# The rank-30 product h = x U of a conditioned two-layer kernel: from split fp32r products on the whole array to native fp32 products in four column groups

## The chip, the cores and the metric

One core of one Trainium2 chip. The metric is the device time of one execution in microseconds (us); smaller is better. The kernel before was run three times: 331.62, 333.56 and 333.42 us, median 333.42 us. Of one execution, 331.55 us long, a profile was taken.

## What is computed

For 16 sequences of 512 tokens with 512 channels (fp32), and a condition vector of 256 numbers for each sequence:

```python
# layer 0: a low-rank residual, K = 30
U = (mu @ W_dec + b_dec).reshape(B, 513, 30)      # one U for each sequence
x = x + x @ (U[:, :512] @ V) + U[:, 512] @ V      # here as h = x U + u_last, then h V
# layer 1: a modulated product
xm = x * styles                                   # per sequence and input channel
y = (xm @ weight.T) * dcoefs
x = x + clip(y + bias, -256, 256)
```

The result has to hold to fp32. TensorE's fast 4-byte type here is fp32r, which keeps fewer bits of an operand, so each fp32 operand is split into a high and a low part, and a product is a sum of products of parts.

## The kernel before

The program is written out engine by engine, with semaphores by hand; each engine takes its instructions in the order in which the code names them, so the order of the code is the schedule. After a setup (weights turned and split, U of all 16 sequences made from W_dec, styles and dcoefs), sequences are handled one after the other. Sequence 0 is handled in the setup, sequence 1 in a section of its own, sequences 2 to 15 in a loop `step(turn, half)` (`run_steps`), two to a turn, with the last two written out behind it.

TensorE (PE) in one step, for the present sequence and for the next (`nxt`):

- `main_tile` 0 to 3, one for each 128 tokens: 12 products of 128x512 into one PSUM bank, three (L829, L830, L831) for each of four channel blocks c: xm_hi w_hi, xm_hi w_lo and xm_lo w_hi. `main_tile` t waits for `y_scaled` of the tile two before, since the two banks `y_ps` alternate.
- within tile 0, `rank_tile` 2 and 3 (L814): h V for a 128-token tile, with tokens as rows, in `r_ps` and `h_ps` alternately, read by VectorE.
- after tile 0, `transpose_x` (L779): 16 transposes of the next x into the four banks `xt_ps`.
- after tile 1, `product_h` (L797): h = x U for the next sequence, eight 128x512 fp32r products into the bank `h_ps`, x_hi and x_lo for each c. The stationary operand `u_stat` holds U in four groups of 32 columns, three times high and once low, so that h stands in groups 0 to 2 of the rows of `h_ps` and the low part's share in group 3.
- after tile 2, `add_rank` (L806): h V is added to the transposed x in `xt_ps`, four products, then `rank_tile` 0 and 1, and then tile 3.

ScalarE (ACT), for the next sequence: `split_xt` (L305) rounds the transposed x to `xt_hi`, four instructions; `stack_h` (L313) copies `h_ps` with the bias u_last to `h_stack`; `split_x1` (L321) makes xm_hi; `prepare` (L328, L331) makes `u_stat` and `tab` of a later sequence.

VectorE (DVE), in a row: `make_x1` 2 and 3 (L472), `clip` 3 of the sequence before (L491), `scale_y` 0 (L485), `split_xt` (L435: xt_lo = xt - xt_hi, four), `clip` 0, `scale_y` 1, `stack_h` (L444: the low part of h into rows 64 to 95 of `h_stack`), `clip` 1, `scale_y` 2, `split_x1` (L453: xm_lo, four), `make_x1` 0 and 1 of the next, `clip` 2, `scale_y` 3, `u_low` (L462: the low part of U).

GpSimd (POOL) adds the bias to y (L683) and y to x (L690). SyncE (SP) issues all large transfers: x in, dcoefs in, x out.

In the setup W_dec is multiplied by `make_u` (L743): native fp32 products with a stationary operand of 32 columns, each channel block t at its own quarter of the array (`tile_position=(0, t * BG)`, BG = 32).

Of the kernel before, what the change touches and what calls it, by code (L numbers as in the profile page):

```python
# [28 lines left out]
def build(nc, x, cond, w_dec, b_dec, v_mat, weight, bias, affine_w, affine_b, out):  # L29
# [4 lines left out]
    GR = P // 4  # L34
    CLAMP = 256.0
# [18 lines left out]
    with ctx:  # L54
# [22 lines left out]
        u_stat = [sb(f"u_stat{n}", [P, CT, 4, GR], fp32r) for n in range(2)]  # L77
# [19 lines left out]
        xt_hi = sb("xt_hi", [P, CT, S], fp32r)  # L97
        xt_lo = sb("xt_lo", [P, CT, S], fp32r)
# [14 lines left out]
        early_hi, early_lo = xm_hi[1], xm_lo[1]  # L113
# [36 lines left out]
        tab_ready = sem("tab_ready")  # L150
        u_hi_done = sem("u_hi_done")
        u_stat_ready = sem("u_stat_ready")
        xt_done = sem("xt_done")
        xt_hi_done = sem("xt_hi_done")
        xt_lo_done = sem("xt_lo_done")
        h_done = sem("h_done")
        h_hi_done = sem("h_hi_done")
        h_stacked = sem("h_stacked")
# [39 lines left out]
        def _(eng):  # L198
# [77 lines left out]
        def _(eng):  # L276
# [23 lines left out]
            def split_xt(turn, half, tiles=range(CT), hi=xt_hi):  # L300
                b = 2 * turn + half
                for c in tiles:

                    eng.wait_ge(xt_done, CT * b + c + 1)
                    eng.activation(hi[:, c, :], xt_ps[:, c, :], ACT.Identity).then_inc(xt_hi_done, 1)  # L305

            def stack_h(turn, half, nth=None, stack=h_stack[:, :], bank=h_ps):
# [16 lines left out]
            def prepare(turn, half):  # L324
# [50 lines left out]
            split_xt(0, 1, range(2), early_hi)  # L375
# [3 lines left out]
            split_xt(0, 1, range(2, CT), early_hi)  # L379
# [19 lines left out]
            def step(turn, half, seen, last=False):  # L399
# [3 lines left out]
                split_xt(*nxt)  # L403
# [10 lines left out]
        def _(eng):  # L414
# [15 lines left out]
            def split_xt(turn, half, tiles=range(CT), hi=xt_hi, lo=xt_lo):  # L430
                b = 2 * turn + half
                for c in tiles:

                    eng.wait_ge(xt_hi_done, CT * b + c + 1)
                    eng.tensor_tensor(lo[:, c, :], xt_ps[:, c, :], hi[:, c, :].bitcast(fp32),  # L435
                                      ALU.subtract).then_inc(xt_lo_done, 1)

            def stack_h(turn, half, nth=None, stack=h_stack, bank=h_ps):
# [17 lines left out]

            def u_low(turn, half, nth=None):
                b = 2 * turn + half
                nth = b if nth is None else nth

                eng.wait_ge(u_hi_done, nth + 1)
                eng.tensor_tensor(u_stat[half][:, :, 3, :], u_all[:, b, :, :], u_stat[half][:, :, 0, :].bitcast(fp32),  # L462
                                  ALU.subtract).then_inc(u_stat_ready, 1)
# [30 lines left out]
            split_xt(0, 0)  # L494
# [23 lines left out]
            eng.wait_ge(bdec_last_loaded, 16 * 3)  # L518
# [17 lines left out]
            for n, k0 in enumerate(range(0, K, KB)):  # L536
# [63 lines left out]
            u_low(1, 1)  # L600
# [16 lines left out]
            def step(turn, half, seen, last=False):  # L617
# [6 lines left out]
                if not last:  # L624
                    split_xt(*nxt)
# [20 lines left out]
                if not (isinstance(turn, int) and turn == B // 2 - 1):  # L646
                    u_low(turn + 1, half)
# [16 lines left out]
        def _(eng):  # L664
# [12 lines left out]
            eng.tensor_copy(dec_last4[:, :, 0:3, 0:K],  # L677
                            dec_last[:, :, :].unsqueeze(2).broadcast_to([P, MT, 3, K])).then_inc(last_ready, 1)
# [47 lines left out]
        def _(eng):  # L726
# [58 lines left out]
            def product_h(turn, half, seen, nth=None, parts=(xt_hi, xt_lo), bank=h_ps):  # L785
# [222 lines left out]
```

## Time and profile before

| | us |
|---|---|
| runs of the kernel before, median (lowest to highest) | 333.42 (331.62 to 333.56) |
| the profiled execution | 331.55 |
| its span, first to last instruction | 329.6 |
| PE busy | 305.3 |
| DVE busy | 236.1 |
| POOL busy | 167.0 |
| ACT busy | 111.2 |

PE is a matrix product's row, PEld that of loading its stationary operand, which overlaps PE. Products are pipelined: a record of one 128x512 product is 0.40 us long, but the next begins about 0.23 us after it began, so what counts is the distance from start to start. A native fp32 product stands in the trace as two records with a load each. "us, us" in a timeline are the start from the span's begin, and the time from the first start to the last end of the instructions merged in that row.

### The profile page before, as it was taken

What the parts mean: (1) busy time and instruction counts of PE and PEld (TensorE: products, weight loads), DVE (VectorE), ACT (ScalarE), POOL (GpSimd) and SP (SyncE); (2) the same over time, 40 slices, a digit from 0 to 9 for tenths busy, and PEclk for the clock granted to TensorE, in tenths of its full rate; (3) what the DMA queues carried; (4) which work ended last, traced back from release to release, by engine and by line L of the source; (5) the groups of instructions that cost most, each with busy time, mean ns of one, the idle gap of its engine ahead of it and who ended that gap; (6) DMA issues with size and microseconds to landing.
All of it is one profiled execution on the core that took longest, in us unless ns stands there. A gap on an engine that the chain in (4) does not pass through costs nothing.

```text
span 329.6 us, 4694 instructions
## 1 busy us (share of the span) xinstructions
PE 305.3 (93%) x1521; PEld 239.1 (73%) x1521; DVE 236.1 (72%) x388; ACT 111.2 (34%) x213; POOL 167.0 (51%) x140
## 2 busy tenths in 40 slices
PE   1869998788899999999999999999999999999992
PEld 1734554656677888888788888888888888888881
DVE  0329500999689988777778787878787878787886
ACT  1626412364042333333333333333333333332300
POOL 4000000759637675757474747474747474747440
PEclk9979999999799999999999999999999999999998
DMA  6999999510513535344434353435353635262133
GB/s 177 391 314 389 386 393 366 212 35 1 195 60 111 189 129 162 129 154 127 156 129 153 126 157 127 158 121 166 114 173 107 179 102 184 92 196 87 73 136 118
DMA packets 30236, 55.82 MB, mean 169 GB/s; under 512 B 2167, under 2 KB 11147, under 8 KB 30227
## 3 DMA queue, kind: packets, MB, share of 16 engines
q1 hardware_dynamic: 29947, 55.67, 49.8%
q10 hardware_dynamic: 280, 0.03, 0.2%
q8 instruction: 5, 0.08, 0.1%
q14 instruction: 4, 0.03, 0.0%
HBM read 38.89 MB, written 16.81 MB: 169 GB/s over the span
## 4 chain that ended last, share of the span: by engine, by line
PE 81%; DMA 8%; DVE 6%; issue 1%; POOL 1%; SPq 1%; ACT 1%; DVEq 0%
PE y_ps L829 16%; PE y_ps L831 16%; PE y_ps L830 16%; PE h_ps L797 8%; PE xt_ps L779 8%; DMA dec<-in_L_cond_W_dec_dram 8%; PE xt_ps L806 4%; PE y_ps L743 3%; PE h_ps L814 2%; PE r_ps L814 2%; DVE y L604 1%; PE r_ps L847 1%; PE xt_ps L829 1%; PE xt_ps L830 1%; PE xt_ps L831 1%
## 5 line engine op out<-in xcount | busy, mean ns | idle before, releaser
L683 POOL TENSOR_TENSOR y<-y,bias_all 128x512 f32<-128x512 f32 x60 | 77.9, 1300 | 90.4 <-DVE y L485 90.4
L829 PE MATMUL y_ps<-w_hi,xm_hi 128*128 128x512 f32 x236 | 95.2, 403 | 3.1 <-DVE y L485 2.2
L831 PE MATMUL y_ps<-w_hi,xm_lo 128*128 128x512 f32 x236 | 93.8, 397 | 0.0
L830 PE MATMUL y_ps<-w_lo,xm_hi 128*128 128x512 f32 x236 | 93.7, 397 | 0.0
L690 POOL TENSOR_TENSOR x<-x,y 128x512 f32<-128x512 f32 x60 | 77.9, 1300 | 0.4 <-DVE y L491 0.4
L829 PEld LDWEIGHTS y_ps<-w_hi,xm_hi 128*128 128x128 f32 x236 | 44.7, 189 | 14.7 <-DVE y L485 2.6
L305 ACT ACTIVATE xt_hi<-xt_ps 128x512 fp32r<-128x512 f32 x60 | 31.2, 604 | 67.3 <-PE xt_ps L779 67.2
L831 PEld LDWEIGHTS y_ps<-w_hi,xm_lo 128*128 128x128 f32 x236 | 44.7, 189 | 10.7
L830 PEld LDWEIGHTS y_ps<-w_lo,xm_hi 128*128 128x128 f32 x236 | 44.7, 189 | 9.8
L485 DVE TENSOR_TENSOR y<-y_ps,d_all 128x512 f32<-128x512 f32 x59 | 40.2, 682 | 10.4 <-PE y_ps L831 10.3
L321 ACT ACTIVATE xm_hi<-xt_ps,tab 128x512 fp32r<-128x512 f32 x60 | 36.5, 688 | 32.4 <-PE xt_ps L806 32.4
L453 DVE SCALAR_TENSOR_TENSOR xm_lo<-xt_ps,tab,xm_hi 128x512 fp32r<-128x512 f32 x60 | 41.2, 744 | 3.4 <-ACT xm_hi L321 3.4
L435 DVE TENSOR_TENSOR xt_lo<-xt_ps,xt_hi 128x512 fp32r<-128x512 f32 x60 | 37.2, 675 | 7.0 <-ACT xt_hi L305 7.0
L491 DVE TENSOR_SCALAR y<-y 128x512 f32<-128x512 f32 x60 | 36.1, 604 | 0.8 <-POOL y L683 0.4
L707 POOL TENSOR_TENSOR y<-y,d_all 128x512 f32<-128x512 f32 x4 | 5.0, 1276 | 51.9 <-DMA d_all<-d_dram 51.9
L313 ACT ACTIVATE h_stack<-h_ps,tab 128x512 fp32r<-128x512 f32 x14 | 9.6, 688 | 61.4 <-PE h_ps L797 61.4
L779 PE MATMUL xt_ps<-ident,x_in 128*128 128x128 f32 x240 | 28.8, 273 | 0.0
L779 PEld LDWEIGHTS xt_ps<-ident,x_in 128*128 128x128 f32 x240 | 27.1, 141 | 2.0
L444 DVE SCALAR_TENSOR_TENSOR h_stack<-h_ps,tab,h_stack 32x512 fp32r<-32x512 f32 x14 | 10.5, 748 | 24.8 <-ACT h_stack L313 24.8
L472 DVE TENSOR_TENSOR x<-r_ps,x_in 128x512 f32<-128x512 f32 x30 | 20.5, 685 | 6.6 <-PE r_ps L814 6.6
L472 DVE TENSOR_TENSOR x<-h_ps,x_in 128x512 f32<-128x512 f32 x30 | 20.5, 685 | 3.2 <-PE h_ps L814 3.2
L797 PE MATMUL h_ps<-xt_hi,u_stat 128*128 128x512 f32 x56 | 22.2, 397 | 0.0
(132 smaller groups left out, 313.1 us busy)
## 6 DMA issues: line engine op xcount, KB each, us to landing
x_in<-in_x_dram SPq DMA_DIRECT2D x15, 1024.0 KB, 7.6
out_dram<-x SPq DMA_DIRECT2D x15, 1024.0 KB, 5.1
dec<-in_L_cond_W_dec_dram SPq DMA_DIRECT2D x14, 1020.0 KB, 12.4
d_all<-d_dram SPq DMA_DIRECT2D x16, 256.0 KB, 3.2
dec<-in_L_cond_W_dec_dram SPq DMA_DIRECT2D x2, 540.0 KB, 9.8
x_in<-in_L_cond_weight_dram SPq DMA_DIRECT2D x1, 1024.0 KB, 8.3
x<-in_x_dram SPq DMA_DIRECT2D x1, 1024.0 KB, 10.5
out_dram<-x SPq DMA_DIRECT2D x3, 256.0 KB, 2.0
```

The costliest lines, as they stand in the source:

```text
L321: eng.activation(xm_hi[half][:, c, :], xt_ps[:, c, :], ACT.Identity, scale=tab[half][:, S0 + c:S0 + c + 1]).then_inc(xm_hi_done, 1)
L435: eng.tensor_tensor(lo[:, c, :], xt_ps[:, c, :], hi[:, c, :].bitcast(fp32), ALU.subtract).then_inc(xt_lo_done, 1)
L453: eng.scalar_tensor_tensor(xm_lo[half][:, c, :], xt_ps[:, c, :], tab[half][:, S0 + c:S0 + c + 1], xm_hi[half][:, c, :].bitcast(fp32), ALU. ...
L472: eng.tensor_tensor(x1[half][:, t, :], rank_ps[t % 2][:, :], x_in[half][:, t, :], ALU.add)\
L485: eng.tensor_tensor(y[:, t, :], y_ps[t % 2][:, :], d_all[half][:, :], ALU.mult)\
L683: eng.tensor_tensor(y[:, t, :], y[:, t, :], bias_all[:, :], ALU.add).then_inc(biased, 1)
L690: eng.tensor_tensor(x1[half][:, t, :], x1[half][:, t, :], y[:, t, :], ALU.add).then_inc(out_ready, 1)
L779: last = eng.matmul(xt_ps[:, c, t * P:(t + 1) * P], (source or x_in[half])[:, t, c * P:(c + 1) * P], ident[:, :], is_transpose=True, start ...
L797: last = eng.matmul(bank[:, :], u_c, parts[part][:, c, :], start=c == 0 and part == 0, stop=c == CT - 1 and part == 1)
L829: eng.matmul(bank, xm_hi[half][:, c, toks], w_hi[:, c, :], start=c == 0, stop=False)
L830: eng.matmul(bank, xm_hi[half][:, c, toks], w_lo[:, c, :], start=False, stop=False)
L831: last = eng.matmul(bank, xm_lo[half][:, c, toks], w_hi[:, c, :], start=False, stop=c == CT - 1)
```

## The change

h = x U is made from x and U as they are, in native fp32, with no split of either. The stationary operand is `u_now` (128x32 per channel block); for each c four products are issued, one for each quarter of the array's columns, and quarter g takes the 128 tokens of tile g. `h_ps` then holds, in its first 128 columns, the tokens of tile g in rows 32g to 32g+31. ACT copies the four quarters, each with the bias, side by side to rows 0 to 31 of `h_stack`, and then these rows in one more copy to rows 32 to 63; DVE makes the low part in rows 64 to 95 with four subtractions. The products with `v_stat` take the first 96 rows of the stack instead of 128. On PE the product moves from behind main tile 1 into it, behind its channel block 1. xt_lo, `u_stat` and `u_low` go, and DVE's `stack_h` now stands before `scale_y` 1 instead of behind it. In the section for sequence 1 the product stays where it was.

```diff
-        u_stat = [sb(f"u_stat{n}", [P, CT, 4, GR], fp32r) for n in range(2)]
+        u_now = [sb(f"u_now{n}", [P, CT, GR]) for n in range(2)]
...
-        xt_hi = sb("xt_hi", [P, CT, S], fp32r)
-        xt_lo = sb("xt_lo", [P, CT, S], fp32r)
+        xt = [sb(f"xt{n}", [P, CT, S]) for n in range(2)]
...
-            def stack_h(turn, half, nth=None, stack=h_stack[:, :], bank=h_ps):
+            def stack_h(turn, half, nth=None, stack=h_stack, bank=h_ps):
...
-                eng.wait_ge(tab_ready, nth + 1)
+                eng.wait_ge(u_ready, nth + 1)
                 eng.wait_ge(h_done, nth + 1)
-                eng.activation(stack, bank[:, :], ACT.Identity, bias=tab[half][:, U0:U0 + 1])\
-                    .then_inc(h_hi_done, 1)
+                for g in range(4):
+                    quarter, toks = slice(g * GR, (g + 1) * GR), slice(g * P, (g + 1) * P)
+                    eng.activation(stack[0:GR, toks], bank[quarter, 0:P], ACT.Identity,
+                                   bias=tab[half][quarter, U0:U0 + 1]).then_inc(h_hi_done, 1)
+                eng.wait_ge(h_hi_done, 4 * (nth + 1))
+                eng.activation(stack[GR:2 * GR, :], stack[0:GR, :].bitcast(fp32), ACT.Identity).then_inc(h_copied, 1)
...
-                eng.activation(u_stat[half][:, :, 0:3, :],
-                               u_all[:, b, :, :].unsqueeze(2).broadcast_to([P, CT, 3, GR]), ACT.Identity)\
-                    .then_inc(u_hi_done, 1)
-                eng.activation(tab[half][:, :], tab_all[:, b, :], ACT.Identity).then_inc(tab_ready, 1)
+                eng.activation(u_now[half][:, :, :], u_all[:, b, :, :], ACT.Identity)
+                eng.activation(tab[half][:, :], tab_all[:, b, :], ACT.Identity).then_inc(u_ready, 1)
...
-                lo = slice(2 * GR, 3 * GR)
-                eng.wait_ge(h_hi_done, nth + 1)
-                eng.scalar_tensor_tensor(stack[lo, :], bank[lo, :], tab[half][lo, U0:U0 + 1],
-                                         stack[lo, :].bitcast(fp32), ALU.add, ALU.subtract)\
-                    .then_inc(h_stacked, 1)
+                for g in range(4):
+                    quarter, toks = slice(g * GR, (g + 1) * GR), slice(g * P, (g + 1) * P)
+                    eng.wait_ge(h_hi_done, 4 * nth + g + 1)
+                    last = eng.scalar_tensor_tensor(stack[2 * GR:3 * GR, toks], bank[quarter, 0:P],
+                                                    tab[half][quarter, U0:U0 + 1], stack[0:GR, toks].bitcast(fp32),
+                                                    ALU.add, ALU.subtract)
+                last.then_inc(h_stacked, 1)
...
-                if n == 4:
-                    split_xt(0, 1, range(1), early_hi, early_lo)
-            split_xt(0, 1, range(1, 2), early_hi, early_lo)
-            u_low(0, 1, 0)
-            split_xt(0, 1, range(2, CT), early_hi, early_lo)
-            u_low(0, 0, 1)
...
-                if not last:
-                    split_xt(*nxt)
...
-                scale_y(turn, half, 1, seen)
                 if not last:
                     stack_h(*nxt)
+                scale_y(turn, half, 1, seen)
...
-                eng.wait_ge(u_stat_ready, (b if nth is None else nth) + 1)
+                eng.wait_ge(u_ready, (b if nth is None else nth) + 1)
...
                 for c in range(CT):
-                    u_c = u_stat[half][:, c, :, :].rearrange("p g k -> p (g k)")
-                    for part, parted in enumerate((xt_hi_done, xt_lo_done)):
-
-                        eng.wait_ge(parted, CT * b + c + 1)
-                        last = eng.matmul(bank[:, :], u_c, parts[part][:, c, :], start=c == 0 and part == 0,
-                                          stop=c == CT - 1 and part == 1)
+
+                    eng.wait_ge(xt_kept, CT * b + c + 1)
+                    for g in range(4):
+                        last = eng.matmul(bank[g * GR:(g + 1) * GR, 0:P], u_now[half][:, c, :],
+                                          xt[half][:, c, g * P:(g + 1) * P], start=c == 0, stop=c == CT - 1,
+                                          tile_position=(0, g * GR))
                 last.then_inc(h_done, 1)
...
+                eng.wait_ge(h_copied, (b if nth is None else nth) + 1)
                 eng.wait_ge(h_stacked, (b if nth is None else nth) + 1)
...
-                main_tile(turn, half, 1, seen)
-                if not last:
-                    product_h(*nxt, seen + 1)
+                main_tile(turn, half, 1, seen,
+                          between=lambda c: product_h(*nxt, seen + 1) if c == 1 and not last else None)
```

On PE, in the step of the loop that handles an odd sequence, the end of main tile 1 and the product stand like this before (h_ps is the bank for h, L829 to L831 are the main tile's products of one channel block):

```order
L829 MATMUL y_ps<-w_hi,xm_hi 128x512
L830 MATMUL y_ps<-w_lo,xm_hi 128x512
L831 MATMUL y_ps<-w_hi,xm_lo 128x512
L788 ISA
L791 REGISTER_ALU
L796 REGISTER_ALU
L797 MATMUL h_ps<-xt_hi,u_stat 128x512
L797 MATMUL h_ps<-xt_lo,u_stat 128x512
L796 REGISTER_ALU
L797 MATMUL h_ps<-xt_hi,u_stat 128x512
L797 MATMUL h_ps<-xt_lo,u_stat 128x512
```

and like this in the changed kernel, where the lines are numbered anew (L802 to L804 are the main tile's, L767 the product):

```order
L802 MATMUL y_ps<-w_hi,xm_hi 128x512
L803 MATMUL y_ps<-w_lo,xm_hi 128x512
L804 MATMUL y_ps<-w_hi,xm_lo 128x512
L759 ISA
L762 REGISTER_ALU
L765 REGISTER_ALU
L767 MATMUL h_ps<-xt,u_now 32x128 x4
L765 REGISTER_ALU
L767 MATMUL h_ps<-xt,u_now 32x128 x4
L765 REGISTER_ALU
L767 MATMUL h_ps<-xt,u_now 32x128 x4
```

Eight products of 128x512 have become sixteen of 32x128, and they stand six main products earlier: channel blocks 2 and 3 of main tile 1 now follow them.

On DVE, at the start of a loop step, the row before is (L485 scales y, L491 clips):

```order
L485 TENSOR_TENSOR y<-y_ps,d_all 128x512
L434 ISA
L435 TENSOR_TENSOR xt_lo<-xt_ps,xt_hi 128x512
L434 REGISTER_ALU
L435 TENSOR_TENSOR xt_lo<-xt_ps,xt_hi 128x512
L434 REGISTER_ALU
L435 TENSOR_TENSOR xt_lo<-xt_ps,xt_hi 128x512
L434 REGISTER_ALU
L435 TENSOR_TENSOR xt_lo<-xt_ps,xt_hi 128x512
L491 TENSOR_SCALAR y<-y 128x512
```

and in the changed kernel (L470 scales y, L476 clips, L436 makes the low part of h):

```order
L470 TENSOR_TENSOR y<-y_ps,d_all 128x512
L476 TENSOR_SCALAR y<-y 128x512
L435 ISA
L436 SCALAR_TENSOR_TENSOR h_stack<-h_ps,tab,h_stack 32x128
L435 REGISTER_ALU
L436 SCALAR_TENSOR_TENSOR h_stack<-h_ps,tab,h_stack 32x128
L435 REGISTER_ALU
L436 SCALAR_TENSOR_TENSOR h_stack<-h_ps,tab,h_stack 32x128
```

The four 128x512 subtractions are gone, and the low part of h, now four short instructions, has moved ahead of the scaling of tile 1.

## Rows read from the trace of the kernel before

**Rows 1.** The page's busy times by engine, and the chain that ended last.
```profile
PE 305.3 (93%) x1521; PEld 239.1 (73%) x1521; DVE 236.1 (72%) x388; ACT 111.2 (34%) x213; POOL 167.0 (51%) x140
PE 81%; DMA 8%; DVE 6%; issue 1%; POOL 1%; SPq 1%; ACT 1%; DVEq 0%
```

**Rows 2.** Windows: the stretch, its length, busy time of each engine, PE's granted clock, DMA.
```profile
57.00:71.00 14.00, 10.81 (x66) 8.97 (x66) 12.29 (x18) 5.82 (x13) 10.08 (x8) 1.00 0.46 163
71.00:84.00 13.00, 10.54 (x52) 8.35 (x53) 12.54 (x18) 6.54 (x13) 10.71 (x9) 1.00 0.01 2
84.00:88.50 4.50, 4.50 (x14) 3.53 (x13) 4.13 (x9) 0.00 (x0) 1.84 (x2) 0.62 0.64 235
...
100.00:180.00 80.00, 80.00 (x378) 65.23 (x377) 65.49 (x108) 26.93 (x53) 49.30 (x39) 1.00 0.44 146
180.00:196.65 16.65, 16.65 (x81) 13.73 (x80) 12.96 (x23) 5.68 (x11) 10.16 (x8) 1.00 0.44 142
```

**Rows 3.** Timeline of one step, 181 to 198 us: start, length, engine, line.
```profile
182.06 2.07 ACT L305 ACTIVATE xt_hi<-xt_ps 128x512 fp32r<-128x512 f32 x4 [4.74 <-PE xt_ps L779]
...
184.56 0.40 PE L829 MATMUL y_ps<-w_hi,xm_hi 128*128 128x512 f32 x1
...
185.94 0.40 PE L797 MATMUL h_ps<-xt_hi,u_stat 128*128 128x512 f32 x1
...
187.80 0.40 PE L829 MATMUL y_ps<-w_hi,xm_hi 128*128 128x512 f32 x1
...
188.78 0.75 DVE L444 SCALAR_TENSOR_TENSOR h_stack<-h_ps,tab,h_stack 32x512 fp32r<-32x512 f32 x1 [1.81 <-ACT h_stack L313]
...
190.60 1.09 PE L806 MATMUL xt_ps<-h_stack,v_stat 128*128 128x512 f32 x4
```

**Rows 4.** Groups by line: busy us, mean ns | idle before.
```profile
L313 ACT ACTIVATE h_stack<-h_ps,tab 128x512 fp32r<-128x512 f32 x14 | 9.6, 688 | 61.4 <-PE h_ps L797 61.4
L529 DVE SCALAR_TENSOR_TENSOR vt_lo<-r_ps,tab_all,vt_hi 128x128 fp32r<-128x128 f32 x4 | 1.1, 344 | 0.3 <-ACT vt_hi L363 0.3
L363 ACT ACTIVATE vt_hi<-r_ps,tab_all 128x128 fp32r<-128x128 f32 x4 | 1.1, 368 | 1.8 <-PE r_ps L866 1.8
L435 DVE TENSOR_TENSOR xt_lo<-xt_ps,xt_hi 128x512 fp32r<-128x512 f32 x60 | 37.2, 675 | 7.0 <-ACT xt_hi L305 7.0
```

**Rows 5.** Timeline of PE and PEld around W_dec's products (L743), four column groups.
```profile
28.10 0.16 PEld L743 LDWEIGHTS y_ps<-dec,cond_t 128*32 128x32 f32 x8
28.10 0.64 PE L743 MATMUL y_ps<-dec,cond_t 128*32 128x510 f32 x4
28.55 0.61 PE L743 MATMUL y_ps<-dec,cond_t 128*32 128x510 f32 x4
29.41 0.61 PE L743 MATMUL y_ps<-dec,cond_t 128*32 128x510 f32 x4
29.95 0.50 PE L829 MATMUL xt_ps<-w_hi,xm_hi 128*128 128x512 f32 x1
30.28 0.39 PE L830 MATMUL xt_ps<-w_lo,xm_hi 128*128 128x512 f32 x1
...
32.61 0.40 PE L831 MATMUL xt_ps<-w_hi,xm_lo 128*128 128x512 f32 x1
32.94 0.64 PE L743 MATMUL y_ps<-dec,cond_t 128*32 128x510 f32 x4
```

**Rows 6.** Timeline: the densest stretch of products on the whole array.
```profile
181.42 1.91 PE L779 MATMUL xt_ps<-ident,x_in 128*128 128x128 f32 x16
```

**Rows 7.** Timeline, 60 to 84 us: PE, DVE and POOL between setup and loop.
```profile
64.80 0.47 PE L797 MATMUL r_ps<-xm_hi,u_stat 128*128 128x512 f32 x1 [2.09 <-issue]
65.82 1.42 DVE L462 TENSOR_TENSOR u_stat<-u_all,u_stat 128x128 fp32r<-128x128 f32 x1
71.31 0.48 PE L829 MATMUL y_ps<-w_hi,xm_hi 128*128 128x512 f32 x1 [0.97 <-DVE xm_lo L453]
83.46 0.50 PE L829 MATMUL y_ps<-w_hi,xm_hi 128*128 128x512 f32 x1 [2.15 <-DVE y L485]
```

More of the change, by code:

```diff
@@ L34, in build @@
     GR = P // 4
+    RANKS = 3 * GR
     CLAMP = 256.0
@@ L111, in build @@
             .rearrange("p (t c) -> p t c", t=NT)
-        early_hi, early_lo = xm_hi[1], xm_lo[1]
         affine_rows = y[:, 0:MT, :].rearrange("p a (t m) -> p (a t) m", m=MU)
@@ L149, in build @@
         u_kept = sem("u_kept")
-        tab_ready = sem("tab_ready")
-        u_hi_done = sem("u_hi_done")
-        u_stat_ready = sem("u_stat_ready")
+        u_ready = sem("u_ready")
         xt_done = sem("xt_done")
-        xt_hi_done = sem("xt_hi_done")
-        xt_lo_done = sem("xt_lo_done")
+        xt_kept = sem("xt_kept")
         h_done = sem("h_done")
         h_hi_done = sem("h_hi_done")
+        h_copied = sem("h_copied")
         h_stacked = sem("h_stacked")
@@ L298, in _, with keep_xt @@
                 eng.activation(w_sq[:, c, :], xt_ps[:, c, :], ACT.Square).then_inc(setup_act, 1)
-            def split_xt(turn, half, tiles=range(CT), hi=xt_hi):
+            def keep_xt(turn, half, tiles=range(CT)):
                 b = 2 * turn + half
@@ L374, in _ @@
                 keep_rows(q)
-            split_xt(0, 1, range(2), early_hi)
+            keep_xt(0, 1, range(2))
             eng.wait_ge(u_kept, U_BANKS)
             prepare(0, 1)
-            split_xt(0, 1, range(2, CT), early_hi)
+            keep_xt(0, 1, range(2, CT))
             prepare(0, 0)
@@ L455, in split_x1 @@
                         .then_inc(xm_lo_done, 1)
[L457 to L463, printed above, removed]
             def make_x1(turn, half, t, seen):
@@ L645, in step @@
                     scale_y(turn, half, 3, seen)
-                if not (isinstance(turn, int) and turn == B // 2 - 1):
-                    u_low(turn + 1, half)
                 if last:
@@ L783, in transpose_x, with product_h @@
                     last.then_inc(xt_done, 1)
-            def product_h(turn, half, seen, nth=None, parts=(xt_hi, xt_lo), bank=h_ps):
+            def product_h(turn, half, seen, nth=None, bank=h_ps):
                 b = 2 * turn + half
-                eng.wait_ge(u_stat_ready, (b if nth is None else nth) + 1)
+                eng.wait_ge(u_ready, (b if nth is None else nth) + 1)
                 if seen >= 1:
@@ L792, in product_h @@
                 for c in range(CT):
-                    u_c = u_stat[half][:, c, :, :].rearrange("p g k -> p (g k)")
-                    for part, parted in enumerate((xt_hi_done, xt_lo_done)):
-                        eng.wait_ge(parted, CT * b + c + 1)
-                        last = eng.matmul(bank[:, :], u_c, parts[part][:, c, :], start=c == 0 and part == 0,
-                                          stop=c == CT - 1 and part == 1)
+                    eng.wait_ge(xt_kept, CT * b + c + 1)
+                    for g in range(4):
+                        last = eng.matmul(bank[g * GR:(g + 1) * GR, 0:P], u_now[half][:, c, :],
+                                          xt[half][:, c, g * P:(g + 1) * P], start=c == 0, stop=c == CT - 1,
+                                          tile_position=(0, g * GR))
                 last.then_inc(h_done, 1)
@@ L802, in add_rank, with rank_tile @@
                 b = 2 * turn + half
+                eng.wait_ge(h_copied, (b if nth is None else nth) + 1)
                 eng.wait_ge(h_stacked, (b if nth is None else nth) + 1)
                 for c in range(CT):
-                    eng.matmul(xt_ps[:, c, :], v_stat[:, c * P:(c + 1) * P], h_stack[:, :], start=False,
+                    eng.matmul(xt_ps[:, c, :], v_stat[0:RANKS, c * P:(c + 1) * P], h_stack[0:RANKS, :], start=False,
                                stop=True, skip_group_check=True).then_inc(x1_done, 1)
-            def rank_tile(turn, half, t, stack=h_stack[:, :], freed=False):
+            def rank_tile(turn, half, t, stack=h_stack, freed=False):
                 b = 2 * turn + half
@@ L813, in rank_tile @@
                     eng.wait_ge(x1_made, NT * b + t - 1)
-                eng.matmul(rank_ps[t % 2][:, :], stack[:, t * P:(t + 1) * P], v_stat[:, :], start=True, stop=True)\
+                eng.matmul(rank_ps[t % 2][:, :], stack[0:RANKS, t * P:(t + 1) * P], v_stat[0:RANKS, :], start=True,
+                           stop=True)\
                     .then_inc(rank_done, 1)
@@ L909, in _ @@
             eng.wait_ge(u_kept, U_BANKS)
-            product_h(0, 1, 0, 0, (early_hi, early_lo), bank=r_ps)
+            product_h(0, 1, 0, 0, bank=r_ps)
             product_h(0, 0, 0, 1, bank=y_ps[1])
@@ L916, in first_in_tile_0 @@
                 if c == 0:
+                    eng.wait_ge(h_copied, 2)
                     eng.wait_ge(h_stacked, 2)
@@ L920, in first_in_tile_0 @@
                     rank_tile(0, 0, 1, first_h)
-                eng.matmul(xt_ps[:, c, :], first_h[:, c * P:(c + 1) * P], va_stat[:, :], start=True, stop=True)\
+                eng.matmul(xt_ps[:, c, :], first_h[0:RANKS, c * P:(c + 1) * P], va_stat[0:RANKS, :], start=True,
+                           stop=True)\
                     .then_inc(first_y_done, 1)
```

25 lines of the change are left out of this document (7 added, 18 removed).

## The prediction

> **What bounds the kernel now.** I read the shares by engine and the chain first. PE is busy 305.3 of the 329.6 us of the span, and it is 81% of the chain that ended last [rows 1]. Then the windows: in the one step from 180.00 to 196.65 PE is busy all 16.65 us, VectorE 12.96 and POOL about 10.2, at the full granted clock [rows 2]. So in the loop nothing is waited for, and the time is PE's count of products times the distance from one start to the next. A PE microsecond taken out of a step shortens the step by as much, as long as no other engine fills up. The timeline of that step gives the places [rows 3]: product_h begins at 185.94, main tile 2 behind it at 187.80, and the products that need its result (add_rank, L806) at 190.60. The product costs 187.80 - 185.94 = 1.86 us, eight starts 0.233 us apart, 14 times in the loop and in the section of sequence 1 (L313 reads its bank 14 times [rows 4]), and two more times in the setup.
>
> Between setup and loop PE is not the bound: in 57 to 71 us it is busy 10.81 of 14 and DVE 12.29, in 71 to 84 us 10.54 of 13 and DVE 12.54 [rows 2]. Before 57 us the loads of W_dec set the pace (DMA is 8% of the chain [rows 1]), and the change leaves them alone but for one tiny transfer: nothing there. The last sequence has no product_h: nothing at the end.
>
> **The new product on PE.** The trace has the same kind of instruction, W_dec's products L743: native fp32, 32 stationary columns, four quarters of the array. Each stands as two records. At 28.10 four begin at once, the next four at 28.55, and the last four of the 16 at 29.41, two sets after that [rows 5]: one set of four takes (29.41 - 28.55)/2 = 0.43 us at 510 columns, so the quarters run side by side, and one record streams a column in 0.84 ns. Native fp32 needs two records, so four quarters together take 0.43 x 2 for one channel block at 510 columns. The new product has 128 columns: 0.43 x 128/510 = 0.107 us a set. Four channel blocks of two records are 8 sets, 0.86 us.
>
> Whether the loads keep up: eight loads of L743 issued from 28.10 on are all over in 0.16 us [rows 5], and one alone lasts about 0.11, so they overlap; and the transposes, 16 records each with a full 128-column load of its own, are over in 1.91 us, 0.12 a record at most [rows 6]. A quarter of the width should load in less. I add 0.02 us for the first load, which stands open: from 28.10 to 28.55 is that much more than 0.43.
>
> **The change of shape on PE.** Around the quarters there is a price. Into them: the last product on the whole array starts at 32.61, its successor of the other shape at 32.94, which is 0.33 us instead of 0.233: 0.10. Out of them: the last set starts at 29.41 and is through at 29.84; the main product starts at 29.95: 0.11. The one behind it comes 0.33 us later (30.28) instead of 0.233: 0.10 [rows 5]. Together 0.31 us. Before, product_h stood among products of its own kind and paid none of it.
>
> So a new product costs 0.86 + 0.02 + 0.31 = 1.19 us, against 1.86: 0.67 us less, and 14 times that is 9.4 us. The ends: if a load of 0.11 us is hidden behind nothing, a set takes 0.215 and the product 8 x 0.215 + 0.33 = 2.05, a loss of 0.19 each time, 2.7 in all; if the change of shape cost nothing, the product is 0.88 and the gain 13.7. I take 9.4, since three of its four prices are read from the same kind of instruction on the same chip, and only the 128 columns are new.
>
> The Trainium skill ("TensorE: Matmul & The Clock Gate", section "Wait — 56ns, not 53.3ns?") speaks against this: it says that, with one way of decoding, the sequencer spends about 62 ns on each matmul, and that this binds once the array's own work is shorter. By that figure, as an estimate from that page, the 32 records would need 1.98 us and with 0.33 for the shape 2.3, so that each product would lose 0.45 us and the 14 some 6.3. The trace agrees only so far as it has no case that contradicts it for long; the four L743 records and eight loads that start as one at 28.10 show that a short burst goes faster.
>
> **Operands and result.** The product's x must be kept by ACT: L305 starts at 182.06 and has all four in 2.07 us, at 184.13 [rows 3]; the product now starts after six main products, at 184.56 + 0.10. That fits by about 0.5 us, and the subtraction L435 that had to follow before is gone. For the result: the product ends near 184.66 + 0.88 = 185.54. Before, the copy L313 began at 188.78 - 0.69 = 188.1, 0.3 behind the product's end [rows 3, 4]. ACT's four copies of 32x128 cost like L363, four in 1.1 us of busy time, since they overlap [rows 4]. The copy to rows 32 to 63 is as long as L313, 0.69, and waits for its predecessor, an estimated 0.1. Together 0.3 + 1.1 + 0.1 + 0.69 = 2.2, so 187.7. DVE's four subtractions are like L529, 0.344 each [rows 4], and end about 0.4 behind the fourth copy, at 187.3. add_rank comes after the other six main products and tile 2: 184.66 + 1.09 + 18 x 0.233 = 189.94. Slack 2.2 us. Even at 0.69 for each small copy (L313's full price) ACT is done 1.7 us later, and it still fits. What queues on DVE behind the waiting subtractions is scale_y 1, which needs the end of main tile 1 (about 187.2) anyhow, and main tile 3 needs it only after 190.
>
> DVE loses four L435 (0.675 each, less in a row [rows 4]) and L462, about 2.8 us, and gets some 1.1 for L444's 0.75: it goes from 12.96 to some 10.5 us of a step that becomes 15.98. POOL's 10.2 fits. ACT gets about 1.2 us more and has 11 idle. x_in is loaded ahead by a sequence. So no other engine takes over, and the DVE relief is worth nothing in the loop. 96 rows instead of 128 in the products with v_stat change no distance (the columns set it): nothing; no row has 96 rows, and at one more change of shape into and out of each of three groups (0.31 each) it would cost 0.93 a step, which would eat the gain; I take nothing, since they stay on the array's full width.
>
> **Once, before the loop.** Here DVE is late: the two products of the setup wait for xm_lo's subtractions and for L462, which ran 1.42 us on DVE (65.82), and the main tile starts at 71.31 [rows 7]. Without L435 and L462 the two products can follow ACT alone: about 63.0 and 64.5 us, add_rank at 66.5 after ACT's five copies, the main tile near 68.5. But ACT then has a second stack of five copies (1.9 us against 0.69) ahead of the next xm_hi, so that channel block 1 gains some 2 us and not 2.8. What comes behind is a chain of ACT copies, POOL and DVE up to 83.46, where PE had waited 2.15 us [rows 7]; DVE stays full there. I take 1.5 us of gain; ends 0 and 2.8. In the section of sequence 1 add_rank stands only nine products (2.1 us) behind product_h, and the stack needs the 2.2 from above: I take 0.1 us of wait, once.
>
> PE's granted clock means 0.62 in the window 84.0 to 88.5 us and 1.00 around it [rows 2], after PE had waited. PE will still wait there, so I leave it; were this stretch of the lower level, 1.2 GHz, to go, 0.38 x 4.5 = 1.7 us more would be won, and a second one would cost as much.
>
> **The sum.** 331.55 - 9.4 - 1.5 + 0.1 = 320.8; I say 321.0 us. The profiled execution is 1.95 longer than its span, and this is carried over. It is 1.9 under the median of the three runs (333.42) and equal to the lowest. I hold to the profiled one; if the higher value is the usual one, the new time is up to 2 us higher, which the range takes in.
>
> **The rivals.**
> - *The sequencer can't feed short products* (slower). No row shows PE sustaining starts closer than 0.107 us a record; the new product wants 32 records and 32 loads in 0.86 us, 27 ns a record. If 0.107 is a floor of issue and, say, only 16 of them are queued ahead, half the product streams in 0.43 and 16 records take 1.71: with 0.33 that is 2.47 us, a loss of 0.61 each, 8.5 in all: 331.55 + 8.5 - 1.4 = 339. It decides from (1.86 - 0.33)/32 = 48 ns a record on. For it: the missing row. Against: the bursts at 28.10 [rows 5]. The page of the Trainium skill named above gives such a floor. 8%.
> - *The quarters don't run side by side at 128 columns* (slower). 16 products of 2 x 0.107 are 3.4 us, with 0.33 3.75: 1.89 x 14 = 26.5, so 357. Against: four starts at once in rows 5. 3%.
> - *Loads in the open*, 2.05 us a product: 331.55 + 2.7 - 1.4 = 333. Nearly no change. For it: short products hide less. Against: rows 6. 5%.
> - *A smaller gain*: 96-row products or a late stack take 0.2 to 0.5 us of each step back: 324 to 328. For it: 0.5 us of slack for x, and a stack that is never seen in the trace. 9%.
> - The forecast, 318 to 324: 75%.
>
> **Chances.** A measurement tells about 1% of this kernel from no change, 3.3 us. Faster by over 1%: the forecast and the smaller gain, 84%. Within 1%: 5%. Slower: 11%. The likeliest alone is 318 to 324; the range goes from 317, where the clock's stretch and more of the head are won, to 328.
>
> **What would show it.** Right: in the loop PE without idle time and a period of 15.98 us instead of 16.65; L767's first start to the next main product's about 1.1 us, sets of four 0.107 apart, the change of shape 0.1 on each of three places. h_stack's last copy some 2 us ahead of add_rank. DVE near 10.5 of 16 us. The first main tile of sequence 1 near 68.5 us. Wrong: PE waiting for ACT at L767 or for h_copied at L778; sets further apart than 0.19 us, where the gain is gone; a 0.3 us gap at L778 or L786, which would be the 96 rows.

## The result, and the profile after

The changed kernel takes 335.25 us (median of 11 runs, 334.09 to 338.78), the kernel before, in the same comparison, 333.11 us (median of 11, 331.62 to 334.63). The ratio is 1.0081, 95% interval 1.0056 to 1.0106: a little slower, where 321.0 us was forecast. The profiled execution took 335.88 us, its span is 334.1; the two profiled executions are 4.3 us apart, the medians 2.1. The page of after, busy times and chain, to be read beside [rows 1]:

```profile
PE 304.6 (91%) x1905; PEld 226.5 (68%) x1905; DVE 236.1 (71%) x356; ACT 130.2 (39%) x277; POOL 166.8 (50%) x140
issue 46%; POOL 24%; PE 12%; DMA 8%; DVE 5%; ACT 2%; SPq 1%; POOLq 1%; DVEq 0%; ACTq 0%
```

DVE is busy 236.1 us in both kernels, although 37.2 us of subtractions (L435, [rows 4]) are gone. And PE, 81% of the chain before, is 12% of it now; POOL has 24%. That hints that the bound has moved, and doesn't show it: one of the experiments below (stack_h ahead of clip 0), whose PE has no gap in a step, has nearly the same chain:

```profile
issue 44%; POOL 25%; PE 13%; DMA 8%; DVE 5%; ACT 2%; SPq 1%; POOLq 1%; DVEq 0%; ACTq 0%
```

The windows and the timeline decide. The windows of after, in the stretches of [rows 2], and one whole step, from transposes to transposes:

```profile
57.00:71.00 14.00, 9.76 (x122) 7.73 (x122) 7.72 (x15) 7.78 (x20) 9.88 (x8) 1.00 0.46 165
71.00:84.00 13.00, 12.29 (x48) 9.77 (x49) 10.93 (x18) 7.09 (x15) 7.94 (x7) 0.74 0.00 1
84.00:88.50 4.50, 3.91 (x18) 2.78 (x16) 2.97 (x6) 0.11 (x1) 4.33 (x4) 1.00 0.10 38
100.00:180.00 80.00, 78.25 (x496) 60.51 (x495) 64.68 (x94) 32.82 (x73) 48.68 (x39) 1.00 0.45 146
180.00:196.65 16.65, 16.39 (x106) 12.63 (x104) 13.56 (x21) 6.87 (x15) 9.94 (x9) 1.00 0.45 140
182.36:199.20 16.84, 16.52 (x106) 12.79 (x105) 13.75 (x21) 6.87 (x15) 10.12 (x8) 1.00 0.45 140
```

A step takes 16.84 us, not 15.98, and PE now waits a little in it (16.52 of 16.84 us busy). DVE is busy 13.75 us of it, where about 10.5 were expected. The timeline of that step, DVE, POOL and the first of PE's rows, says why (L470 is scale_y, L476 clip, L436 stack_h, L654 POOL's bias add, L661 POOL's x += y):

```profile
182.36 1.91 PE L750 MATMUL xt_ps<-ident,x_in 128*128 128x128 f32 x16
...
183.89 1.29 POOL L661 TENSOR_TENSOR x<-x,y 128x512 f32<-128x512 f32 x1
183.96 1.50 DVE L476 TENSOR_SCALAR y<-y 128x512 f32<-128x512 f32 x1 [0.20 <-POOL y L654]
185.38 0.68 DVE L470 TENSOR_TENSOR y<-y_ps,d_all 128x512 f32<-128x512 f32 x1
185.60 1.08 PE L767 MATMUL h_ps<-xt,u_now 128*32 128x128 f32 x32
186.14 1.28 POOL L654 TENSOR_TENSOR y<-y,bias_all 128x512 f32<-128x512 f32 x1 [0.96 <-DVE y L470]
...
187.38 1.29 POOL L661 TENSOR_TENSOR x<-x,y 128x512 f32<-128x512 f32 x1
187.45 1.50 DVE L476 TENSOR_SCALAR y<-y 128x512 f32<-128x512 f32 x1 [1.39 <-POOL y L654]
...
188.98 1.44 DVE L436 SCALAR_TENSOR_TENSOR h_stack<-h_ps,tab,h_stack 32x128 fp32r<-32x128 f32 x4
...
190.45 0.69 DVE L470 TENSOR_TENSOR y<-y_ps,d_all 128x512 f32<-128x512 f32 x1
...
192.54 1.50 DVE L476 TENSOR_SCALAR y<-y 128x512 f32<-128x512 f32 x1 [1.40 <-POOL y L654]
...
195.35 0.19 PEld L802 LDWEIGHTS y_ps<-w_hi,xm_hi 128*128 128x128 f32 x1 [0.54 <-DVE xm_lo L446]
...
197.92 0.50 PE L786 MATMUL r_ps<-v_stat,h_stack 96*128 96x512 f32 x1 [0.21 <-DVE x L457]
198.39 0.41 DVE L476 TENSOR_SCALAR y<-y 128x512 f32<-128x512 f32 x1
```

Two things happen behind scale_y 0 and behind scale_y 1. The clip needs the bias that POOL adds in between, and now stands right behind: it waits 1.39 us. Then, when that bias add ends, POOL starts its next add (187.38) 0.07 us before DVE starts the clip (187.45), and the clip lasts 1.50 us instead of 0.41. Clip 3 of the sequence before (183.96) has only make_x1 2 and 3 ahead of it, which now wait for nothing: it waits 0.20 us, and is as long. So three of the four clips of a step last 1.50 us.

The same stretch of the kernel before, DVE and POOL:

```profile
181.31 1.27 POOL L690 TENSOR_TENSOR x<-x,y 128x512 f32<-128x512 f32 x1
...
182.23 0.64 DVE L491 TENSOR_SCALAR y<-y 128x512 f32<-128x512 f32 x1
182.79 0.68 DVE L485 TENSOR_TENSOR y<-y_ps,d_all 128x512 f32<-128x512 f32 x1
183.39 2.47 DVE L435 TENSOR_TENSOR xt_lo<-xt_ps,xt_hi 128x512 fp32r<-128x512 f32 x4
...
184.79 1.29 POOL L690 TENSOR_TENSOR x<-x,y 128x512 f32<-128x512 f32 x1
185.78 0.59 DVE L491 TENSOR_SCALAR y<-y 128x512 f32<-128x512 f32 x1
...
188.30 1.29 POOL L690 TENSOR_TENSOR x<-x,y 128x512 f32<-128x512 f32 x1
...
189.56 0.43 DVE L491 TENSOR_SCALAR y<-y 128x512 f32<-128x512 f32 x1
...
195.59 0.42 DVE L491 TENSOR_SCALAR y<-y 128x512 f32<-128x512 f32 x1
```

The four clips took 0.64 + 0.59 + 0.43 + 0.42 = 2.08 us of a step, and take 3 x 1.50 + 0.41 = 4.91 now. L435 and L462 gave back 2.47 + 0.28 us, and stack_h takes 1.44 instead of 0.75: 12.96 - 2.75 + 0.69 + 2.83 = 13.73, which is the busy time. With the waits for POOL, 13.75 + 1.39 + 1.40 + 0.20 = 16.74 of the step's 16.84 us: DVE's work and its waits for POOL fill the step. Such a closed sum is called a ring below. PE waits for DVE in two places, for xm_lo (195.35) and for x (197.92). The clip's group, of after and then of before:

```profile
L476 DVE TENSOR_SCALAR y<-y 128x512 f32<-128x512 f32 x60 | 70.8, 1183 | 39.2 <-POOL y L654 39.2
```
```profile
L491 DVE TENSOR_SCALAR y<-y 128x512 f32<-128x512 f32 x60 | 36.1, 604 | 0.8 <-POOL y L683 0.4
```

Together 34.7 us more of work and 38.4 more of waiting. Before, the four L435 stood between scale_y 0 and clip 0, and stack_h between scale_y 1 and clip 1. In both gaps POOL's bias add and most of its next add went by (clip 0 starts 0.30 us before the end of that add, 186.08, and clip 1 0.03 before 189.59). The change empties the first and moves stack_h out of the second, to a place where it delays scale_y 1.

By stretches of the span (before, after): up to the transposes of sequence 3, 97.88 and 97.88 us; the 12 steps to the last transposes, 200.07 and 202.44; from there to the end, 31.65 and 33.78, probably since DVE enters the last sequence late.

### The profile page after: what moved, and what is told of

It is laid out like the page before. It is cut to its first block, busy times and chain, and to the rows that moved or that the text cites. A ratio compares the mean times of both kernels' runs of the same rounds, so it can differ in the third digit from the quotient of the medians.

```text
span 334.1 us, 5493 instructions
## 1 busy us (share of the span) xinstructions
PE 304.6 (91%) x1905; PEld 226.5 (68%) x1905; DVE 236.1 (71%) x356; ACT 130.2 (39%) x277; POOL 166.8 (50%) x140
## 4 chain that ended last, share of the span: by engine, by line
issue 46%; POOL 24%; PE 12%; DMA 8%; DVE 5%; ACT 2%; SPq 1%; POOLq 1%; DVEq 0%; ACTq 0%
POOL x L661 21%; DMA dec<-in_L_cond_W_dec_dram 8%; PE y_ps L714 3%; POOL y L654 3%; PE xt_ps L750 1%; DVE y L579 1%; PE r_ps L820 1%; DVE y L470 1%; PE xt_ps L802 1%; ACT h_stack L312 1%; PE xt_ps L804 1%; PE xt_ps L803 1%; PE y_ps L873 1%; PE y_ps L802 1%; DVE y L581 1%
## 5 line engine op out<-in xcount | busy, mean ns | idle before, releaser
L654 POOL TENSOR_TENSOR y<-y,bias_all 128x512 f32<-128x512 f32 x60 | 77.6, 1295 | 92.0 <-DVE y L470 92.0
L802 PE MATMUL y_ps<-w_hi,xm_hi 128*128 128x512 f32 x236 | 98.1, 416 | 5.4 <-DVE xm_lo L446 3.8
L476 DVE TENSOR_SCALAR y<-y 128x512 f32<-128x512 f32 x60 | 70.8, 1183 | 39.2 <-POOL y L654 39.2
L804 PE MATMUL y_ps<-w_hi,xm_lo 128*128 128x512 f32 x236 | 93.7, 397 | 0.0
L661 POOL TENSOR_TENSOR x<-x,y 128x512 f32<-128x512 f32 x60 | 77.8, 1298 | 0.4 <-DVE y L476 0.4
L302 ACT ACTIVATE xt<-xt_ps 128x512 f32<-128x512 f32 x64 | 33.4, 602 | 84.2 <-PE xt_ps L750 84.2
L802 PEld LDWEIGHTS y_ps<-w_hi,xm_hi 128*128 128x128 f32 x236 | 44.8, 190 | 24.6 <-issue 9.2
L804 PEld LDWEIGHTS y_ps<-w_hi,xm_lo 128*128 128x128 f32 x236 | 44.8, 190 | 10.6
L470 DVE TENSOR_TENSOR y<-y_ps,d_all 128x512 f32<-128x512 f32 x59 | 40.2, 681 | 0.4
L312 ACT ACTIVATE h_stack<-h_ps,tab 32x128 fp32r<-32x128 f32 x56 | 20.2, 361 | 29.5 <-PE h_ps L767 28.5
L436 DVE SCALAR_TENSOR_TENSOR h_stack<-h_ps,tab,h_stack 32x128 fp32r<-32x128 f32 x56 | 19.5, 348 | 2.4 <-ACT h_stack L312 1.3
L714 PE MATMUL y_ps<-dec,cond_t 128*32 128x510 f32 (+1 forms) x128 | 16.0, 602 | 4.4 <-DMA dec<-in_L_cond_W_dec_dram 4.3
L523 DVE TENSOR_TENSOR u_all<-y_ps,bdec_col 128x256 f32<-128x256 f32 (+1 forms) x6 | 3.0, 579 | 21.3 <-PE y_ps L873 21.3
```

The source lines that it names most:

```text
L302: eng.activation(xt[half][:, c, :], xt_ps[:, c, :], ACT.Identity).then_inc(xt_kept, 1)
L470: eng.tensor_tensor(y[:, t, :], y_ps[t % 2][:, :], d_all[half][:, :], ALU.mult)\
L476: eng.tensor_scalar(y[:, t, :], y[:, t, :], CLAMP, -CLAMP, ALU.min, ALU.max).then_inc(clipped, 1)
L654: eng.tensor_tensor(y[:, t, :], y[:, t, :], bias_all[:, :], ALU.add).then_inc(biased, 1)
L661: eng.tensor_tensor(x1[half][:, t, :], x1[half][:, t, :], y[:, t, :], ALU.add).then_inc(out_ready, 1)
L802: eng.matmul(bank, xm_hi[half][:, c, toks], w_hi[:, c, :], start=c == 0, stop=False)
```

## The experiments

The theories. A: clip 0, right behind its scale_y, waits for POOL and is stretched, and that takes up what L435's removal gave. B: stack_h ahead of scale_y 1 is what makes a step long. C: the head of the program and its stretch of lower clock. They became D: what counts is whether something stands in the gap between a scale_y and its clip (POOL's round trip); stack_h is such a filling and stands in the wrong place.

**Useless work in the place of the subtractions** (change kept): four 128x512 subtractions into an unused buffer.

```diff
+        filler = dec[1][:, :, :, :].rearrange("p m t n -> p (m t n)")[:, 0:CT * S]\
+            .rearrange("p (c s) -> p c s", c=CT)
...
                 scale_y(turn, half, 0, seen)
+                if not last:
+                    n_half, n_b = nxt[1], 2 * nxt[0] + nxt[1]
+                    eng.wait_ge(y_scaled, NT * (2 * turn + half))
+                    for c in range(CT):
+                        eng.wait_ge(xt_kept, CT * n_b + c + 1)
+                        eng.tensor_tensor(filler[:, c, :], xt_ps[:, c, :], xt[n_half][:, c, :], ALU.subtract)
```


> The changed kernel with four subtractions of 128x512 put back on DVE between scale_y 0 and clip 0, reading the same PSUM and SBUF tiles as the old xt_lo ones, their result used by nobody. Theory A (the clip is the trouble: without the subtractions it starts just as POOL starts its next add, and lasts until that add is over, 1.50 us instead of 0.41 to 0.6; DVE, which takes its queue in order, becomes the bound): useless work makes the kernel faster; clip 0 is back under 0.7 us, the period of a step falls from 16.84 towards 16.0 us, time 322 to 328. Theory B (stack_h ahead of scale_y 1 is the trouble, clips don't matter): 2.4 us more on DVE in each step, 336 or more. Theory C (PE's granted clock explains it): no change, 335.

335.52 us (ratio 1.0065, 1.0032 to 1.0099), step 16.86: 2.5 us a step of added work cost nothing. Clip 0 now waits for nothing and takes 0.59 us. So the removal of xt_lo gave VectorE nothing here: 1.39 of waiting and 0.9 of stretch came in its place. A was wrong, though, in expecting the kernel to become faster (322 to 328); the time is near what B and C gave (336 or more, 335).

**The clip over every second element** (`rearrange("p (a b) -> p b a", b=2)`), to see whether the stretch hangs on the access pattern.

> The changed kernel with the clip reading and writing its 512 elements in the order even ones, then odd ones (stride 2), nothing else. Theory A, with the addition that the clip's fast form takes a port that POOL's add also needs: the strided form is slower by itself (about 0.6 instead of 0.41) but doesn't wait for POOL, mean clip 0.6 to 0.7 instead of 1.18, period 15.98 us, time 321 to 325. Theory B: clips don't matter, 334 to 336. If the strided form waits for POOL too, the mean clip stays near 1.2 us and the time near 335.

335.96 us (1.0104, 1.0032 to 1.0176). Clips with a stride last 1.50 us beside POOL's add and 0.42 alone, like the plain ones. The stride changes nothing, as the last case of the expectation had it; this told nothing apart on the cause.

**stack_h behind scale_y 1 again**, all else as changed.

```diff
                     clip(turn, half, 0)
+                scale_y(turn, half, 1, seen)
                 if not last:
                     stack_h(*nxt)
-                scale_y(turn, half, 1, seen)
```


> The changed kernel with DVE's stack_h back behind scale_y 1, as in the kernel before. Theory B: this was the trouble, 321 to 325. Theory A: scale_y 1 no longer waits behind 1.44 us of short subtractions, but the clips still last 1.5 us; part of the gain, 327 to 333, mean clip still above 1.0 us.

324.62 us (322.61 to 325.71), ratio 0.973 (0.9663 to 0.9797). The order of two calls is worth 10.6 us against the changed kernel: B's range (321 to 325), and faster than A's (327 to 333). The timeline of DVE in this kernel:

```profile
182.27 1.50 DVE L476 TENSOR_SCALAR y<-y 128x512 f32<-128x512 f32 x1 [1.39 <-POOL y L654]
184.37 0.69 DVE L470 TENSOR_TENSOR y<-y_ps,d_all 128x512 f32<-128x512 f32 x1 [0.60 <-PE y_ps L804]
185.09 1.44 DVE L436 SCALAR_TENSOR_TENSOR h_stack<-h_ps,tab,h_stack 32x128 fp32r<-32x128 f32 x4
186.56 1.40 DVE L476 TENSOR_SCALAR y<-y 128x512 f32<-128x512 f32 x1
```

Clip 0 still pays both prices, the wait and the stretch, and that costs nothing. Clip 1 waits for nothing now, though it still lasts 1.40 us, and scale_y waits for PE (0.60): DVE has time to spare. From transposes to transposes PE has no gap:

```profile
178.38:194.36 15.98, 15.98 (x105) 12.97 (x104) 13.43 (x20) 6.86 (x15) 10.07 (x9) 1.00 0.45 148
```

**The kernel before without xt_lo's subtractions in the loop.** In the loop h is then made from x_hi alone, twice; the low part of x is left out of it.

> The kernel before without the four xt_lo subtractions of each loop step; the product takes xt_hi in place of xt_lo, so it leaves out the low part of x in h, and PE's instructions are as many and as long as before. Theory A: the clips of the kernel before get longer by this alone, from a mean of 0.60 to over 1.0 us, and although DVE lost 2.4 us of work a step, the kernel is not faster: 332 to 336. Theory B: clips stay short, 333. A clip mean near 0.6 would speak against A.

332.52 us (0.9976, 0.9944 to 1.0008). The loop's subtractions are 32.2 of the 37.2 us of L435 (5.0 stand ahead of the loop and stay). The clips go from 36.1 to 48.4 us, and their wait for POOL from 0.4 to 18.9: 30.8 of the 32.2 us come back. The mean clip, 0.81 us, lies between the two theories (over 1.0, near 0.6). The time told nothing apart: PE bounds this kernel with or without them.

**stack_h ahead of clip 0**: still ahead of scale_y 1, but in a gap. This parts B from D.

```diff
                 if last:
                     end_whole_tile(half, 0)
-                else:
-                    clip(turn, half, 0)
                 if not last:
                     stack_h(*nxt)
+                    clip(turn, half, 0)
                 scale_y(turn, half, 1, seen)
```


> VectorE's order: scale_y 0, stack_h, clip 0, scale_y 1. Theory D (after each scale_y the clip must wait out POOL's bias add, some 1.4 us, and other work standing between the two is free): the four subtractions fill clip 0's wait, so a step takes about 16.0 us as in the run with the stack late, total 324 to 327 us. Rival B (what counts is that scale_y 1 isn't held back by the stack ahead of it): the stack is still ahead of scale_y 1, so a step stays at about 16.8 us, total 334 to 336 us.

324.38 us (323.85 to 327.29), ratio 0.9754 (0.9683 to 0.9825), step 15.99. D holds, and B in its plain form falls. DVE's rows:

```profile
180.37 0.68 DVE L470 TENSOR_TENSOR y<-y_ps,d_all 128x512 f32<-128x512 f32 x1
182.59 1.51 DVE L436 SCALAR_TENSOR_TENSOR h_stack<-h_ps,tab,h_stack 32x128 fp32r<-32x128 f32 x4 [1.55 <-ACT h_stack L312]
184.14 0.43 DVE L476 TENSOR_SCALAR y<-y 128x512 f32<-128x512 f32 x1
184.60 0.69 DVE L470 TENSOR_TENSOR y<-y_ps,d_all 128x512 f32<-128x512 f32 x1
186.69 1.49 DVE L476 TENSOR_SCALAR y<-y 128x512 f32<-128x512 f32 x1 [1.40 <-POOL y L653]
```

Clip 0 comes when POOL's next add is over, and takes 0.43 us; clip 1, now with nothing in its gap, pays both prices. It is enough that stack_h stands in one of the two gaps. The first experiment, too, filled the gap of clip 0, but with added work, while stack_h stood in neither gap: D is right only as a sum over the whole step, of the work and of the waits that no needed work covers.

**POOL's x += y on half the columns** (changed kernel otherwise; half of the second residual add is left out).

```diff
-                eng.tensor_tensor(x1[half][:, t, :], x1[half][:, t, :], y[:, t, :], ALU.add).then_inc(out_ready, 1)
+                eng.tensor_tensor(x1[half][:, t, 0:C // 2], x1[half][:, t, 0:C // 2], y[:, t, 0:C // 2],
+                                  ALU.add).then_inc(out_ready, 1)
```


> POOL's last add x += y handles 256 of the 512 columns of each tile (the residual add of the other half is left out). Theory E (a clip that runs beside this add lasts until the add has ended, 1.50 us): the clips behind scale_y 0 and 1 fall to about 0.9 us or less, a step loses 1 to 2 us of VectorE's chain, total 324 to 328 us, PE bound again. Rival F (the clip's length has another cause, such as its place behind a wait): clips stay at 1.4 to 1.5 us and the total at 333 to 336 us.

320.35 us (319.73 to 321.0), ratio 0.9611 (0.9556 to 0.9665), step 15.98, with the stack still where the change put it. POOL and DVE:

```profile
182.95 1.30 POOL L654 TENSOR_TENSOR y<-y,bias_all 128x512 f32<-128x512 f32 x1 [3.26 <-DVE y L470]
...
184.20 0.74 POOL L661 TENSOR_TENSOR x<-x,y 128x256 f32<-128x256 f32 x1
184.28 0.94 DVE L476 TENSOR_SCALAR y<-y 128x512 f32<-128x512 f32 x1 [1.41 <-POOL y L654]
```

The wait is the same, 1.41 us; the clip follows the add's length. It ends 0.28 us behind the add (185.22 against 184.94), as at full width (188.95 against 188.67). So the clip is not slowed in proportion: it stands until POOL's add is through. The rival, a cause other than this add, falls. The clips that meet the add late fit as well: in the kernel before, the clip at 182.23 ends at 182.87, 0.29 behind the add's 182.58, and the one at 185.78 at 186.37, 0.29 behind 186.08. The time is below the range of theory E too (324 to 328). It is 3.8 us of span below the kernel with the stack late, 2.0 of them ahead of sequence 3's transposes (95.87 against 97.85), 0.6 in the loop and 1.2 behind the last ones (30.49 against 31.72): there, too, DVE or POOL may be late, which was not looked into.

**The product's place, and the useless work once more**, both with the stack late: product_h behind main tile 1 again, and the four subtractions of the first experiment.

> The stack late, and PE's product back behind main tile 1, where it stood before the change. Theory D (the loop is set by VectorE's order and POOL's round trip, not by the product's place): the result of the product comes some 1.4 us later, the subtractions wait a little on VectorE and clip 1 comes later, but add_rank still finds the stack; a step takes 16.0 to 16.2 us, total 324 to 327 us. Rival P (the place inside main tile 1 is needed to hide the copies and subtractions): PE waits for the stack at L778 in each step, 0.5 us or more, total 331 us or more.

> The stack late, and four useless 128x512 subtractions behind scale_y 0 in the place of those that the change took out (2.5 us of VectorE). Theory D (they only fill the time in which clip 0 waits for POOL's bias and is stretched by its next add): clip 0 falls to about 0.4 us, a step stays at 16.0 us, total 324 to 326 us. Rival R (the relief of VectorE does carry the gain once the stack is late): a step grows by 0.5 us or more, total 331 us or more.

323.71 us (0.9697, 0.9653 to 0.9741) and 323.40 us (0.970, 0.966 to 0.974), steps 15.99 and 15.99, both medians just under the lower end of D's ranges. Neither the early place nor the relief of DVE, each taken back by itself, carries any of the gain; rivals P and R fall. The window of one step with the useless work: DVE has 14.85 us and PE still no gap.

```profile
177.34:193.33 15.99, 15.99 (x106) 12.97 (x105) 14.85 (x24) 6.86 (x15) 10.11 (x9) 1.00 0.46 148
```

**The setup.** The last of W_dec's products starts at 55.87 us before and at 57.51 after, and in the experiments built on either within 0.25 us of these. The only transfer that the change adds there is a fourth small load. So the four were issued by ScalarE at its start (stack late otherwise), and the fourth load was added, to an unused column, to the kernel before.

> The stack late as before, and the four loads of bdec_last issued by ScalarE at its start, none by SyncE between the loads of W_dec. Theory G (the fourth small load between W_dec's chunks is what ends W_dec's products 1.6 us later): the last of these products begins at 56 us or before instead of 57.5, total 323 us. Rival H (the delay comes from elsewhere in the setup): it begins at 57.3 to 57.6 us and the total stays at 324 to 325 us.

> The kernel before with one more small load (30 numbers of b_dec, to a column that nothing reads) behind its three. Theory G: the last of W_dec's products begins 1.6 us later, at about 57.5 us instead of 55.9, and the total rises by up to 1.6 us to 335. Rival H: it stays at 55.9 to 56.0 us, total 333 us.

The first: 56.77 us for the last product, total 324.58 (0.9753, 0.9678 to 0.9828). The second: 56.07 us, total 333.01 (0.9992, 0.9959 to 1.0024). The extra load by itself is worth 0.2 us of the 1.6; with all four taken out of SyncE's row the products start 0.7 earlier than in the kernel with the stack late (57.49), and not 1.5 as theory G had it. Where the rest comes from stays open.

## Why the prediction was wrong

**The step that failed** is the sentence "So no other engine takes over, and the DVE relief is worth nothing in the loop", with what it rests on, that DVE "goes from 12.96 to some 10.5 us of a step that becomes 15.98". The second half of the sentence is true (2.5 us of useless work a step cost nothing, with the stack early or late), the first isn't: DVE took over. The sum counted DVE's busy time as if its parts did not depend on their neighbours: left out were 3.0 us a step of waiting for POOL, 2.8 of longer clips and 0.3 of stack_h (1.44 where 1.1 was put), which with 10.5 make 16.6 of the 16.84.

**What let it take over** is the sentence "What queues on DVE behind the waiting subtractions is scale_y 1, which needs the end of main tile 1 (about 187.2) anyhow". The subtractions did not wait for ACT; they were held back by clip 0 (187.45 + 1.50), and scale_y 1 came at 190.45, 2.2 us behind the end of its tile at about 188.2. The prediction named the move of stack_h and asked only whether the stack is in time for add_rank; it didn't ask what had stood in that gap. Four runs cross the two things that the change did to DVE's row: with the stack early 335.25 us, and 335.52 with useless work in the place of the subtractions; with the stack late 324.62 and 323.40. So the place of stack_h made the kernel slow, and the removal of the subtractions neither made it slow nor helped. No rival had this mechanism: the slower ones were all on PE.

**The product itself** came out as forecast. It starts 0.32 us behind the last product of full shape, lasts 1.01 us to the next start, and the one after that comes 0.34 later:

```profile
185.28 0.39 PE L804 MATMUL y_ps<-w_hi,xm_lo 128*128 128x512 f32 x1
185.60 1.08 PE L767 MATMUL h_ps<-xt,u_now 128*32 128x128 f32 x32
186.61 0.51 PE L802 MATMUL y_ps<-w_hi,xm_hi 128*128 128x512 f32 x1
186.95 0.39 PE L803 MATMUL y_ps<-w_lo,xm_hi 128*128 128x512 f32 x1
```

That is 1.01 + 0.09 + 0.11 = 1.21 us against 1.19, and a step of 15.98 or 15.99 us wherever PE sets it. The 96 rows cost nothing (0.23 us from start to start at L786 and behind it). The loop of the kernel with the stack late is 7.6 us shorter over 12 steps (200.07 to 192.43); 12 x 0.67 = 8.0 was the term. The Trainium skill ("TensorE: Matmul & The Clock Gate", section "Wait — 56ns, not 53.3ns?") would have made it longer, at 62 ns a matmul; the trace has 32 records in 1.01 us, 32 ns each, so that price is not paid here.

**Copies, loads, x_in:** in time; ACT's four copies last 1.52 us in a row, the fifth 0.63, DVE's four 1.44 (1.1, 0.69 and some 1.1 expected). The waits for them stood only ahead of the loop.

**Once, before the loop:** −1.5 us was forecast. The timeline of after, for [rows 7]:

```profile
64.66 1.35 PE L767 MATMUL r_ps<-xt,u_now 128*32 128x128 f32 x32 [0.32 <-issue]
65.88 1.08 PE L767 MATMUL y_ps<-xt,u_now 128*32 128x128 f32 x32
...
68.36 1.20 PE L778 MATMUL xt_ps<-h_stack,v_stat 96*128 96x512 f32 x4 [1.41 <-ACT h_stack L315]
...
71.30 0.47 PE L802 MATMUL y_ps<-w_hi,xm_hi 128*128 128x512 f32 x1 [1.74 <-DVE xm_lo L446]
```

From the last W_dec product to the main tile are 57.51 to 71.30, 13.8 us, against 15.4 before: the 1.6 us were won as forecast, and lost again to the later end of W_dec, which had been put at nothing. PE waits twice here (1.41 and 1.74 us), and from 71.9 to 78.8 us its granted clock is at the lower level (mean 0.51 in the window): 0.49 x 6.9 = 3.4 us lost, where before it was 1.7. That eats the two products' 1.3 us in this stretch. So the head gave 0 where −1.5 and −1.3 were in the sum. That is most of why the best kernels here that leave nothing out are at 323.4 to 324.6 and not at 321; the rest is that the sum started from the profiled 331.55, 1.6 us under the median of the kernel before. That the waits bring the lower clock is read from their order alone; no run took them away.

**The granted clock in the loop** is 1.00, before and after. Theory C doesn't part the changed kernel from the one with the stack late: both have the same stretch of the lower level.

## What to carry to other kernels

For each engine with a fixed order, add up not its busy time but its ring: its work, plus every wait for another engine's answer that no needed work covers. Before work is taken out of an engine, or moved, ask which wait it covers: here the subtractions and stack_h each covered one of POOL's bias adds, one cover would have been enough, and the order of two calls was worth as much as the whole product. A gain on the bounding engine needs the new step length checked against every other engine's ring, not against its share.

## What was not expected of the hardware

A clip on VectorE, fp32 from SBUF to SBUF, that starts 0.07 us behind a GpSimd add of two SBUF operands lasts 1.50 us instead of 0.41, and ends 0.28 us behind it; with the add at half width 0.94; with a stride of two still 1.50. The Trainium skill ("SBUF — State Buffer", section "SBUF: two separate sides") has the rule: the two engines share one pair of ports under an exclusive lock, for which a VectorE operation in a two-port mode must wait until the other is through. The two widths agree with it. That the clip waits for the end of the add is shown here; that the ports are the reason is the page's, and no run here takes them apart from another cause. The rule would have given the price of the clips, once it was seen that they would start with POOL's next add.
